# Cross-attention and a mixture of experts on one core: the empty visit to the experts' code is dropped, the last gates stand beside the places, and half of the hidden rounding moves to ScalarE

## Chip, cores and metric

The kernel runs on 1 core of one Trainium2 chip. The metric is the device time of one launch in microseconds (us); less is better.

## The reference

```python
# x (16, 224, 512); ctx (16, 750, 512); 16 heads of 32; 8 experts, hidden size 2048
q = layernorm(x) @ Wq.T * 32 ** -0.5;  k, v = ctx @ Wk.T, ctx @ Wv.T
x = x + (sigmoid(q k^T) v) @ Wo.T                     # per head; no softmax
z = layernorm(x).reshape(T, D)                        # T = 3584 tokens
probs = softmax(z @ W_sw + b_sw);  route = argmax(probs)
factor = pmax / stop_gradient(pmax)
pos = rank of the token among those of its expert;  keep = pos < T // 8   # capacity 448
h = gelu(buf[e] @ W1[e] + b1[e]);  y = h @ W2[e] + b2[e]
x = x + where(keep, y[route, pos], z * factor)
```

Everything is float32. The kernel gets near that precision on TensorE by splitting an operand into a rounded part (hi, type fp32r) and the remainder (lo), and adding three products: hi x hi, hi x lo, lo x hi.

## The kernel before, in words

**Attention.** The 16 batch rows are done one after the other (`body`, the first and the last written out, 14 in a loop). Each projects keys, values and queries, takes 24 score tiles through a sigmoid and multiplies them with the values. The output projection, second norm, routing and placing of row b-1 are spread through row b, so for the last row they stand alone at the end. That end is the passage from attention to the experts.

**The passage.** After the last `body`, PE runs `project_o` twice (L1369, L1370). DVE adds the residual and takes the norm with POOL's help (L1100 to L1107, `xn2`, which the profile calls xn). PE transposes the tokens (`turn`), ACT and DVE split them (`turned`), PE computes the router's logits (`route`), DVE picks the expert (`choose`), PE counts tokens ahead of each (`count`), and DVE makes the places (`place_tokens`) and the gates (`gates`). `spread_tokens` builds a one-hot matrix of the last row's tokens by slot, and PE adds these to rows gathered from memory (`first_inputs`). `keep_warm` is two matmuls whose result nobody reads.

**The experts.** For each of 8 experts the weights arrive in 8 chunks (512 KB of W1, 512 KB of W2) on SP's queue. ACT rounds each chunk to hi, DVE subtracts to get lo. PE computes two hidden tiles of 128 features by up to 448 slots per chunk (`hidden`, 24 matmuls) and, one chunk behind, adds their share of the output (`outputs`, 24 matmuls). Between them ACT applies the gelu from PSUM into `hid`, DVE rounds `hid` into `hid_hl[.., 0, ..]` and subtracts into `hid_hl[.., 1, ..]` (`split_hidden`). Every engine but PE does this for full width for every expert. PE alone looks at how many tokens an expert got (`loads`): with at most 112 it takes `steps_one`, which multiplies the unsplit float32 weights and `hid` (lines L1421 and L1434) for one tile of 112 slots; with at most 336 it takes `steps(e, 3)`, else `steps(e, 4)`. For this input the experts take, in order, 1, 4, 4, 3, 4, 4, 1 and 1 tiles. In `steps` PE waits for `h_lo` of DVE; in `steps_one` only for the gelu.

POOL gathers each expert's rows, adds the bias to the gathered residual in one long addition (L571) and scatters the results. SP's loads of chunk c wait for chunk c-4 to be split and used.

**The order on PE.** The experts' loop stands inside a loop of two stages. In stage 0, with a made-up load of 112 for one round, PE passes through the branches of `expert` and computes nothing: this is the empty visit. In stage 1 it runs `last_routes`, `first_inputs` and the 8 experts. The code of an expert is laid out as four tiles, three tiles, one tile, then the next expert's first hidden chunk and the turning of the outputs. The values for stage 0 are put into `loads` by three memsets at the start of DVE's program (L788); the real loads are copied by L1115, ahead of the last gates.

## Time and profile before

| | us |
|---|---|
| median of 3 runs | 1699.13 |
| lowest, highest | 1695.72, 1700.07 |
| profiled execution | 1704.18 |
| its span | 1702.5 |
| PE busy (matmuls) | 1637.5 (96%) |
| DVE busy | 772.9 (45%) |
| ACT busy | 773.2 (45%) |
| POOL busy | 312.5 (18%) |

The busy shares are means over stages with different limits. PE's 96% falls to 9 and 8 tenths in slices 28 to 30 of 40 (the passage) and to 7 and 5 tenths in the last two (two experts with one tile). Columns of a timeline row: start, duration, engine, line, operation, output and input with their shapes, count, and in brackets how long the engine had been idle and what released it. A chain row has start, duration, and what the last-ending chain of work was doing; "issue" is time in which the engine waited for nothing that the profile shows.

### The profile page before, as it was taken

To read this page: it belongs to the slowest core of one execution; us is meant where nothing else is said; L and a number is where in the kernel's file an instruction comes from. 1 tells how busy PE (TensorE), PEld (TensorE's weight loads), DVE (VectorE), ACT (ScalarE), POOL (GpSimd) and SP (SyncE) were. 2 spreads that over 40 slices of the span, in tenths; PEclk is the share of its full clock that TensorE was granted. 3 is DMA by queue.
4 is the path that set the end of the run, shared out by engine and by line. 5 is a ranking of instruction groups with operands and counts; after the bars stand their busy time and mean duration, and the time that the engine had idled before them with its cause. 6 is when DMAs were issued, how large, how long until landed. Compare 5 with 4: busy or idle time off the path is not lost.

```text
span 1702.5 us, 33444 instructions
## 1 busy us (share of the span) xinstructions
PE 1637.5 (96%) x11707; PEld 1401.0 (82%) x11708; DVE 772.9 (45%) x1581; ACT 773.2 (45%) x1167; POOL 312.5 (18%) x316
## 2 busy tenths in 40 slices
PE   7999999999999999999999999969899999999975
PEld 6888888888888888888888888846699999999853
DVE  5224334243342433424424234137745656655687
ACT  3634536345354463543634536345434344343554
POOL 0001011010110111101011011033332232413144
PEclk9999999999999999999999999989899999999987
DMA  8556574565655645547456464554444345434453
GB/s 228 133 125 135 128 168 107 135 129 132 157 117 130 147 113 152 134 118 165 106 139 137 125 171 103 101 189 129 152 137 142 135 137 171 154 113 134 158 176 107
DMA packets 102766, 236.99 MB, mean 139 GB/s; under 512 B 29403, under 2 KB 31835, under 8 KB 102608
## 3 DMA queue, kind: packets, MB, share of 16 engines
q1 hardware_dynamic: 89712, 208.15, 45.6%
q0 software_dynamic: 13024, 28.46, 7.0%
q8 instruction: 17, 0.28, 0.1%
q14 instruction: 13, 0.11, 0.0%
HBM read 127.58 MB, written 22.05 MB: 88 GB/s over the span
## 4 chain that ended last, share of the span: by engine, by line
PE 90%; DVE 4%; issue 2%; DMA 1%; POOL 0%; ACT 0%; SPq 0%; DVEq 0%; POOLq 0%; ACTq 0%
PE ps_four L1170 16%; PE ps_four L1145 15%; PE ps_four L1452 12%; PE ps_scores L1208 11%; PE ps_four L1226 9%; PE ps_scores L1475 5%; PE ps_scores L1484 5%; PE ps_four L1180 5%; PE ps_four L1188 5%; DVE w_hl L781 2%; PE ps_four L1237 2%; PE ps_four L1194 1%; DVE hid_hl L1063 1%; PE ps_four L1408 0%; DMA probs<-ctx_t 0%
## 5 line engine op out<-in xcount | busy, mean ns | idle before, releaser
L640 ACT ACTIVATE probs<-ps_scores 125x896 f32<-125x896 f32 x384 | 347.5, 919 | 141.4 <-PE ps_scores L1208 140.6
L1145 PE MATMUL ps_four<-ctx_hl,wk_hl 128*128 128x376 f32 x1488 | 300.2, 338 | 0.0
L1170 PE MATMUL ps_four<-wv_hl,ctx_hl 128*125 128x512 f32 x1152 | 272.5, 394 | 0.0
L1170 PEld LDWEIGHTS ps_four<-wv_hl,ctx_hl 128*125 128x125 f32 x1152 | 213.1, 185 | 52.8
L1145 PEld LDWEIGHTS ps_four<-ctx_hl,wk_hl 128*128 128x128 f32 x1488 | 246.9, 189 | 6.8 <-issue 5.4
L1208 PEld LDWEIGHTS ps_scores<-q_st,k_st 96*125 96x125 f32 x1536 | 203.1, 188 | 45.2 <-issue 34.3
L1208 PE MATMUL ps_scores<-q_st,k_st 96*125 96x224 f32 x1536 | 234.1, 280 | 2.9 <-DMA k_st<-kq_hl 1.7
L1452 PE MATMUL ps_four<-xs_hl,w_hl 128*128 128x448 f32 (+1 forms) x1032 | 213.0, 362 | 11.1 <-DVE xs_hl L781 11.1
L781 DVE TENSOR_TENSOR kq_hl<-ps_four,kq_hl 128x375 fp32r<-128x375 f32 x128 | 69.8, 548 | 334.0 <-ACT kq_hl L618 333.9
L1452 PEld LDWEIGHTS ps_four<-xs_hl,w_hl 128*128 128x128 f32 x1032 | 191.6, 191 | 27.4 <-DVE xs_hl L781 11.8
L781 DVE TENSOR_TENSOR w_hl<-w_raw,w_hl 128x1024 fp32r<-128x1024 f32 x128 | 163.1, 1314 | 102.0 <-ACT w_hl L712 99.1
L628 ACT COPY v_sb<-ps_four 125x512 f32<-125x512 f32 x96 | 56.4, 588 | 294.3 <-PE ps_four L1170 294.3
L1226 PE MATMUL ps_four<-probs,v_sb 125*32 125x224 f32 x3072 | 172.0, 357 | 0.1
L733 ACT ACTIVATE hid<-ps_four,b1s 128x448 f32<-128x448 f32 x128 | 79.5, 634 | 119.1 <-PE ps_four L1452 111.8
L1226 PEld LDWEIGHTS ps_four<-probs,v_sb 125*32 125x32 f32 x3072 | 86.6, 109 | 53.4 <-issue 15.3
L712 ACT CAST w_hl<-w_raw 128x1024 fp32r<-128x1024 f32 x64 | 67.5, 1055 | 126.9 <-PE ps_scores L1475 59.2
L618 ACT CAST kq_hl<-ps_four 128x375 fp32r<-128x375 f32 x128 | 60.5, 473 | 102.6 <-PE ps_four L1145 74.2
L1180 PE MATMUL ps_four<-tok_hl,wq_hl 128*128 128x224 f32 x768 | 99.9, 281 | 2.5 <-DVE tok_hl L781 2.5
L554 POOL DMA_INDIRECT out<-y_sb,tok x32 | 50.1, 1565 | 276.3 <-DVE y_sb L1074 269.6
L1475 PE MATMUL ps_scores<-hid_hl,w_hl 128*128 128x448 f32 (+1 forms) x480 | 96.2, 356 | 0.0
L1180 PEld LDWEIGHTS ps_four<-tok_hl,wq_hl 128*128 128x128 f32 x768 | 93.7, 197 | 2.7 <-DVE tok_hl L781 2.7
L1484 PE MATMUL ps_scores<-hid_hl,w_hl 128*128 128x448 f32 (+1 forms) x480 | 95.9, 355 | 0.0
(154 smaller groups left out, 1756.6 us busy)
## 6 DMA issues: line engine op xcount, KB each, us to landing
k_st<-kq_hl SPq DMA_DIRECT2D x762, 93.8 KB, 2.1
w_raw<-w SPq DMA_DIRECT2D x128, 512.0 KB, 4.5
q_st<-kq_hl SPq DMA_DIRECT2D x192, 112.0 KB
ctx_raw<-ctx_t SPq DMA_DIRECT2D x32, 375.0 KB, 4.6
x_in<-x SPq DMA_DIRECT2D x16, 448.0 KB, 3.9
x_res<-x SPq DMA_DIRECT2D x16, 448.0 KB, 4.3
xrows<-rows POOLq DMA_DIRECT2D x16, 448.0 KB, 3.7
out<-xn POOLq DMA_DIRECT2D x16, 448.0 KB, 8.8
```

Source lines behind the costliest of these rows:

```text
L640: nc.scalar.activation(probs[0:SP, i % PB].rearrange("p (a h) l -> p a (h l)", a=2), ps_s[0:SP, i % 2, :, 0:2 * L], ACT.Sigmoid).then_inc( ...
L733: nc.scalar.activation(hid[:, f % 4, :], ps_h[:, f % 4, 0:CAP], ACT.Gelu, bias=b1s[:, e, f:f + 1], scale=STRETCH).then_inc(gelu_done, 1)
L781: return v.tensor_tensor(dst, whole, hi.bitcast(F32), ALU.subtract)
L1145: last = mm(bank[:, 0:HALF + 1], w_hl["k"][:, a, k, g * P:(g + 1) * P], ctx_hl[:, c, k, h * (HALF - 1):h * (HALF - 1) + HALF + 1], start=( ...
L1170: last = mm(v_bank(b, t)[0:SP, :], ctx_hl[:, a, k, t * SP:(t + 1) * SP], w_hl["v"][:, c, k, :], start=(k == 0 and n == 0), stop=(k == KC - ...
L1180: last = mm(q_bank[i][:, part * L:(part + 1) * L], w_hl["q"][:, a, k, g * P:(g + 1) * P], tok_hl[:, c, k, :], start=(k == 0 and n == 0), s ...
L1188: last = mm(bank[0:TP, :], o_hl[:, a, g, i * TP:(i + 1) * TP], w_hl["o"][:, c, g, :], start=(g == 0 and n == 0), stop=(g == G - 1 and n == 2))
L1208: last = mm(ps_s[0:SP, i % 2, j // 2, (j % 2) * L:(j % 2 + 1) * L], k_st[0:96, g % 2, j, t * SP:(t + 1) * SP], q_st[0:96, j, g, :], start= ...
L1226: done = mm(o_out(g)[HD * j:HD * (j + 1), 0:L], v_sb[0:SP, t, HD * h:HD * (h + 1)], probs[0:SP, i % PB, j, :], start=(t == 0), stop=(t == ...
L1452: last = mm(ps_h[:, f % 4, 0:n_slots], w1_hl[:, c % 2, a, k, m * P:(m + 1) * P], xs_hl[:, d, k, 0:n_slots], start=(k == 0 and n == 0), sto ...
L1475: last = mm(out_rows, left, right, start=(first and n == 0), stop=(m == NF - 1 and n == 2), skip_group_check=True)
L1484: return mm(ps_y[:, i, 0:tiles * TP], w2_hl[:, 0, d, m, i * P:(i + 1) * P], hid_hl[:, m, a, 0:tiles * TP], start=start, stop=(m == NF - 1 ...
```

## The change

1. PE: the two stages are gone. Where stage 0 stood, PE runs six times `keep_warm(2)`, that is 12 matmuls of 448 columns, right behind the output projection. The code of an expert is laid out as one tile, four tiles, three tiles.
2. DVE: `place_tokens` and `gates` of the last row are one function, `place_and_gate`. Four gate operations come ahead of the wait for the counts, the others stand between operations of the places. `loads` is copied once, after `spread_tokens`, and PE waits for that copy ahead of `first_inputs`. The three memsets go.
3. ACT and DVE: for the even hidden tile of each chunk (f % 2 == 0) ACT applies the gelu twice, first into `hid_hl[.., 0, ..]`, which rounds it, then into `hid`. DVE's copy is left for odd tiles only.

```diff
@@ ACT, gelu @@
+                if f % NF == 0:
+                    nc.scalar.activation(hid_hl[:, f % 4, 0, :], ps_h[:, f % 4, 0:CAP], ACT.Gelu,
+                                         bias=b1s[:, e, f:f + 1],
+                                         scale=STRETCH).then_inc(h_hi, 1)
                 nc.scalar.activation(hid[:, f % 4, :], ps_h[:, f % 4, 0:CAP], ACT.Gelu,
@@ DVE, start @@
-            for place, number in ((0, TP), (2 * E, 1), (2 * E + 1, E)):
-                v.memset(loads[0:1, place:place + 1], number).then_inc(loads_ready, 1)
@@ DVE, new function @@
+            def place_and_gate(r, bank):
+
+                dve.wait_ge(router_sig, 2 * r + 2)
+                link(v.reciprocal(sgn[:], sgn[:]))
+                link.done()
+                link(v.tensor_tensor(prb[:], sgp[:], sgn[:], ALU.mult))
+                link.done()
+                link(v.tensor_reduce(tot, prb[:], AX_X, ALU.add))
+                link.done()
+                link(v.reciprocal(rtot, tot))
+                dve.wait_ge(pos_out, r + 1)
+                link.done()
...
+                link(v.tensor_tensor(posb[:], before, cum[:, None, :].broadcast_to([TP, NT, E]), ALU.add))
+                link(v.tensor_tensor(eoff[:], hot[:], base, ALU.mult))
+                link(v.tensor_tensor(prb[:], prb[:], wide(rtot), ALU.mult))
+                link.done()
+                v.tensor_tensor(cum[:], bank[0:TP, NT * E:(NT + 1) * E], cum[:], ALU.add).then_inc(counts_read, 1)
+                link(v.tensor_tensor(posb[:], posb[:], hot[:], ALU.mult))
+                link(v.tensor_reduce(eslot, eoff[:], AX_X, ALU.add))
+                link(v.tensor_reduce(pmax, prb[:], AX_X, ALU.max))
+                link.done()
+                link(v.tensor_reduce(pos, posb[:], AX_X, ALU.add))
+                link(v.reciprocal(rpmax, pmax))
+                link.done()
...
@@ DVE, split_hidden @@
-                if not (isinstance(e, int) and e == 0 and f < 4):
-
-                    dve.wait_ge(y_chunk, CH * e + f // 2 - 1)
-                v.tensor_copy(hid_hl[:, f % 4, 0, :], hid[:, f % 4, :]).then_inc(h_hi, 1)
-                dve.wait_ge(h_hi, FT * e + f + 1)
+                if f % NF:
+                    if not (isinstance(e, int) and e == 0 and f < 4):
+
+                        dve.wait_ge(y_chunk, CH * e + f // 2 - 1)
+                    v.tensor_copy(hid_hl[:, f % 4, 0, :], hid[:, f % 4, :]).then_inc(h_cast, 1)
+                    dve.wait_ge(h_cast, CH * e + f // NF + 1)
+                else:
+                    dve.wait_ge(h_hi, CH * e + f // NF + 1)
@@ DVE, the passage @@
-            place_tokens(B - 1, ps_c)
+            place_and_gate(B - 1, ps_c)
+            spread_tokens()
             dve.wait_ge(counts_read, B + 1)
-            v.tensor_copy(loads[0:1, E:2 * E], cum[0:1, :]).then_inc(loads_ready, 1)
-            gates(B - 1)
-            spread_tokens()
+            v.tensor_copy(loads[:], cum[0:1, :]).then_inc(loads_ready, 1)
@@ PE, the experts @@
+            def expert(e):
+
+
+                load = pe.value_load(loads[0:1, bass.ds(e, 1)])
+                with pe.If(load < TP + 1):
+                    steps_one(e)
+                with pe.Else():
+                    with pe.If(load > 3 * TP):
                         steps(e, NST)
+                    with pe.Else():
+                        steps(e, 3)
...
+            with pe.Fori(0, 6):
+                keep_warm(2)
+            last_routes()
+            pe.wait_ge(loads_ready, 1)
+            first_inputs()
+            with pe.Fori(0, E) as e:
+                expert(e)
```

The order of the instructions on PE behind the output projection, before (L1188 is the projection, L1194 the transposes of the tokens):

```order
L1188 MATMUL ps_four<-wo_hl,o_hl 112x512 x24
L1573 UNCONDITIONAL_BRANCH
L1574 COMPARE_AND_BRANCH
L1194 MATMUL ps_four<-cst,xn 128x112 x8
L1377 UNCONDITIONAL_BRANCH
```

and in the changed kernel (its lines are some 40 further on; L1295 is `keep_warm`):

```order
L1228 MATMUL ps_four<-wo_hl,o_hl 112x512 x24
L1608 UNCONDITIONAL_BRANCH
L1295 MATMUL ps_four<-o_hl 112x448 x2
L1608 REGISTER_ALU
L1608 COMPARE_AND_BRANCH
L1234 MATMUL ps_four<-cst,xn 128x112 x8
L1417 UNCONDITIONAL_BRANCH
```

The branch of the stage loop (L1574), which in its first turn led over the transposes and into the experts' code, is gone, and a loop of fillers stands there.

DVE between the one-hot rows of the chosen expert (hot) and the spread matrix (slot_of), before, from the end of the choice (posb, eoff, pos belong to the places, sgn, prb to the gates; red holds the small results):

```order
L885 TENSOR_TENSOR hot<-cand,red 112x16
L933 TENSOR_TENSOR posb<-ps_four,cum 112x16
...
L1115 CAST loads<-cum 1x8
L891 RECIPROCAL sgn<-sgn 112x16
L893 TENSOR_TENSOR prb<-sgp,sgn 112x16
L895 TENSOR_REDUCE red<-prb 112x2
L897 RECIPROCAL red<-red 112x2
L899 TENSOR_TENSOR prb<-prb,red 112x16
L901 TENSOR_REDUCE red<-prb 112x2
L903 RECIPROCAL red<-red 112x2
L905 TENSOR_TENSOR red<-red 112x2
L912 TENSOR_SCALAR slot_of<-slots,red 112x448 x2
```

and now:

```order
L887 TENSOR_TENSOR hot<-cand,red 112x16
L956 RECIPROCAL sgn<-sgn 112x16
L958 TENSOR_TENSOR prb<-sgp,sgn 112x16
L960 TENSOR_REDUCE red<-prb 112x2
L962 RECIPROCAL red<-red 112x2
L968 TENSOR_TENSOR posb<-ps_four,cum 112x16
L969 TENSOR_TENSOR eoff<-hot,cst 112x16
L970 TENSOR_TENSOR prb<-prb,red 112x16
L972 TENSOR_TENSOR cum<-ps_four,cum 112x8
...
L914 TENSOR_SCALAR slot_of<-slots,red 112x448 x2
L1157 CAST loads<-cum 1x8
```

The first four gate operations moved ahead of the places, the rest among them, and the copy of the loads moved from ahead of the gates to behind the spread.

ACT in the middle of an expert, one chunk, before (L705 and L712 round the weights) and now:

```order
L705 CAST w_hl<-w_raw 128x1024
L729 REGISTER_ALU
L733 ISA
L733 ACTIVATE hid<-ps_four,b1s 128x448
L729 REGISTER_ALU
L733 ISA
L733 ACTIVATE hid<-ps_four,b1s 128x448
L712 CAST w_hl<-w_raw 128x1024
```

```order
L705 CAST w_hl<-w_raw 128x1024
L729 REGISTER_ALU
L734 ISA
L734 ACTIVATE hid_hl<-ps_four,b1s 128x448
L737 ACTIVATE hid<-ps_four,b1s 128x448
L729 REGISTER_ALU
L737 ISA
L737 ACTIVATE hid<-ps_four,b1s 128x448
L712 CAST w_hl<-w_raw 128x1024
```

One activation per chunk is added; on DVE one cast per chunk is gone.

## Rows read from the trace of the kernel before

**Rows 1.** Busy time by stretch: busy us (instructions) per engine, PEclk, DMA share, GB/s

```profile
1155.78:1167.90 12.12, 10.59 (x38) 6.65 (x39) 7.76 (x17) 2.75 (x8) 4.50 (x4) 0.86 0.14 38
1176.30:1197.30 21.00, 21.00 (x121) 14.77 (x119) 20.72 (x25) 16.31 (x21) 14.02 (x8) 1.00 0.93 292
1256.00:1280.00 24.00, 24.00 (x121) 22.24 (x120) 12.52 (x18) 9.19 (x11) 0.32 (x1) 1.00 0.36 127
```

**Rows 2.** The chain of waits in order of time: start, us, what; the passage

```profile
1139.26 5.92 issue
1145.18 1.75 PE ps_four L1194 x8
```

**Rows 3.** DMA queues from 1138 to 1139 and from 1144 to 1145 us: packets, MB, share

```profile
q8 instruction: 1, 0.02, 5.8%
...
q8 instruction: 1, 0.02, 8.2%
```

**Rows 4.** The chain of waits in an attention row, at full clock

```profile
1031.37 1.54 PE ps_four L1237 x16
```

**Rows 5.** Timeline of the passage, DVE and PE

```profile
1148.08 2.35 DVE L781 TENSOR_TENSOR w_hl<-w_raw,w_hl 128x1024 fp32r<-128x1024 f32 x2
1148.22 3.24 PE L1237 MATMUL ps_four<-sw_hl,tok_hl 128*112 128x128 f32 x16
...
1151.50 0.17 DVE L871 TENSOR_TENSOR lg<-ps_four,bsw 112x16 f32<-112x16 f32 x1 [1.08 <-PE ps_four L1237]
...
1152.83 0.17 DVE L884 TENSOR_TENSOR hot<-cand,red 112x16 bf16<-112x16 f32 x1
...
1154.17 0.17 DVE L933 TENSOR_TENSOR posb<-ps_four,cum 112x16 f32<-112x16 f32 x1 [1.07 <-PE ps_four L1249]
...
1155.78 1.80 PE L1389 MATMUL ps_four<-cst,xs_in 112*128 112x112 f32 x16 [1.65 <-DVE loads L1115]
...
1157.34 0.94 DVE L912 TENSOR_SCALAR slot_of<-slots,red 112x448 f32<-112x448 f32 x2
...
1167.90 5.09 PE L1452 MATMUL ps_four<-xs_hl,w_hl 128*128 128x448 f32 x24 [1.53 <-DVE xs_hl L781]
```

**Rows 6.** Timeline of expert 0, DVE, one cycle

```profile
1186.23 2.35 DVE L781 TENSOR_TENSOR w_hl<-w_raw,w_hl 128x1024 fp32r<-128x1024 f32 x2
...
1188.50 0.39 DVE L1063 CAST hid_hl<-hid 128x448 fp32r<-128x448 f32 x1
1188.92 0.62 DVE L781 TENSOR_TENSOR hid_hl<-hid,hid_hl 128x448 fp32r<-128x448 f32 x1
...
1190.52 2.35 DVE L781 TENSOR_TENSOR w_hl<-w_raw,w_hl 128x1024 fp32r<-128x1024 f32 x2
```

**Rows 7.** Timeline of expert 0, ACT, one cycle (asked from 1183 us)

```profile
1182.48 0.63 ACT L733 ACTIVATE hid<-ps_four,b1s 128x448 f32<-128x448 f32 x1
1183.54 1.05 ACT L712 CAST w_hl<-w_raw 128x1024 fp32r<-128x1024 f32 x1 [0.44 <-issue]
...
1185.44 1.15 ACT L733 ACTIVATE hid<-ps_four,b1s 128x448 f32<-128x448 f32 x2
1187.03 1.05 ACT L712 CAST w_hl<-w_raw 128x1024 fp32r<-128x1024 f32 x1 [0.44 <-issue]
```

**Rows 8.** Timeline of expert 7, POOL's addition

```profile
1678.07 4.58 POOL L571 TENSOR_TENSOR res_b<-res,b_sb 112x2048 f32<-112x2048 f32 x1 [1.19 <-DMA res<-out,tok]
```

**Rows 9.** Timeline of PE, the first hidden chunk of experts 1 and 7

```profile
1210.31 7.45 PE L1452 MATMUL ps_four<-xs_hl,w_hl 128*128 128x448 f32 x24 [4.75 <-DVE xs_hl L781]
...
1647.60 7.27 PE L1452 MATMUL ps_four<-xs_hl,w_hl 128*128 128x448 f32 x24 [4.87 <-DVE xs_hl L781]
```

**Rows 10.** DMA queues from 995 to 1060 us, in an attention row

```profile
q1 hardware_dynamic: 3572, 7.61, 45.7%
q0 software_dynamic: 255, 0.91, 4.9%
```

**Rows 11.** DMA queues from 1146 to 1702 us, the last of them

```profile
q14 instruction: 6, 0.05, 0.0%
```

More of the change, by code:

```diff
@@ L252, in whole @@
         w1_hi, w1_lo, w2_hi, w2_lo = sem("w1_hi"), sem("w1_lo"), sem("w2_hi"), sem("w2_lo")
-        h_out, gelu_done, h_hi, h_lo = sem("h_out"), sem("gelu_done"), sem("h_hi"), sem("h_lo")
+        h_out, gelu_done, h_hi, h_cast, h_lo = sem("h_out"), sem("gelu_done"), sem("h_hi"), sem("h_cast"), sem("h_lo")
         y_chunk, y_ready = sem("y_chunk"), sem("y_ready")
@@ L949, in place_tokens @@
                 link(v.tensor_scalar(token, token, float(L), None, ALU.add))
+            def place_and_gate(r, bank):
[9 more added lines that the diff above has]
+                link.done()
+                bank = bank[:, 2 * L:512]
+                before = bank[0:TP, 0:NT * E].rearrange("p (i e) -> p i e", e=E)
+                dve.wait_ge(counts_read, r + 1)
+                link(v.tensor_tensor(posb[:], before, cum[:, None, :].broadcast_to([TP, NT, E]), ALU.add))
[10 more added lines that the diff above has]
+                link.done()
+                link(v.tensor_scalar(spare, pos, float(CAP), NOWHERE, ALU.is_ge, ALU.mult))
+                link(v.tensor_scalar(dropped, pos, float(CAP), 1.0, ALU.is_ge, ALU.mult))
+                link(v.tensor_tensor(position, pos, eslot, ALU.add))
+                link(v.tensor_tensor(factor, pmax, rpmax, ALU.mult))
+                link.done()
+                dve.wait_ge(numbered, 16 * NT * r + 16)
+                v.tensor_tensor(slot_i[:], position, spare, ALU.add).then_inc(placed, 1)
+                v.tensor_copy(tok_i[:], token).then_inc(placed, 1)
             def finish(r):
@@ L1548, in steps_one @@
                     outputs_whole(e, 3, half)
-            def expert(e, stage):
-                load = pe.value_load(loads[0:1, bass.ds(stage * E + e, 1)])
-                with pe.If(load > 3 * TP):
-                    with pe.If(stage > 0):
-                        steps(e, NST)
-                with pe.Else():
-                    with pe.If(load > TP):
-                        with pe.If(stage > 0):
-                            steps(e, 3)
-                    with pe.Else():
-                        with pe.If(stage > 0):
-                            steps_one(e)
-                with pe.If(stage > 0):
-                    with pe.If(e < E - 1):
-                        hidden(e + 1, 0)
-                    with pe.If(load > TP):
-                        turn_outputs(e, NST)
-                    with pe.Else():
-                        turn_outputs(e, 1)
-            pe.wait_ge(loads_ready, 3)
-            with pe.Fori(0, 2) as stage:
-                with pe.If(stage > 0):
-                    last_routes()
-                    pe.wait_ge(loads_ready, 4)
-                    first_inputs()
-                rounds = pe.value_load(loads[0:1, bass.ds(2 * E + stage, 1)], min_val=1, max_val=E)
-                with pe.Fori(0, rounds) as e:
-                    expert(e, stage)
+            def expert(e):
[4 more added lines that the diff above has]
+                    with pe.If(load > 3 * TP):
+                        steps(e, NST)
+                    with pe.Else():
+                        steps(e, 3)
+                with pe.If(e < E - 1):
+                    hidden(e + 1, 0)
+                with pe.If(load < TP + 1):
+                    turn_outputs(e, 1)
+                with pe.Else():
+                    turn_outputs(e, NST)
+            with pe.Fori(0, 6):
[5 more added lines that the diff above has]
+                expert(e)
 def cross_attention_experts(nc, x, ctx_t, wq_t, wk_t, wv_t, wo_t, w_sw, b_sw, w1, b1, w2, b2, consts, out):
@@ L1587, in cross_attention_experts @@
     out_rows = out.rearrange("b l d -> (b l) d")
-    with nc.sbuf_tensor("loads", [1, 2 * sh.E + 2], I32) as loads:
+    with nc.sbuf_tensor("loads", [1, sh.E], I32) as loads:
         whole(nc, sh, x, ctx_t, wk_t, wv_t, wq_t, wo_t, w_sw, b_sw, w1, w2, b1, b2, consts, table, xrows, loads, out_rows)
```

## Prediction

> **What bounds the kernel now.** I read the busy shares by stretch first, then the chain of waits in order of time, then the timeline where the chain leaves TensorE. In the attention stage and in the experts with three or four tiles TensorE never rests: from 1256 to 1280 us it is busy 24.00 of 24.00 us, while DVE works 12.5 and ACT 9.2 [rows 1]. Nothing moved onto ACT or off DVE can change those stretches. What is left lies in two kinds of places. One is the passage from attention to the experts, 1129.5 to 1167.9 us, a chain of small steps over PE, ACT, DVE and POOL at TensorE's lower clock for part of it. The other is the experts with one tile: number 0 (1172 to 1210 us) and the last two (1606 us to the end). There PE needs little (its fp32 matmuls on unsplit weights), but DVE still splits every weight chunk and every hidden chunk in full width, and DVE is busy 20.72 of 21.00 us [rows 1].
>
> In the passage the chain holds 5.92 us put down to issue: the normalized tokens are ready at 1139.26 and the first transpose starts at 1145.18 [rows 2]. This is the empty visit. It jumps over the code of four, three and one tiles, and the instruction queue q8 fetches 16 KB pieces meanwhile: one each near 1138, 1141 and 1144 us, the first and last shown [rows 3], some 3.2 us apart (6.4 for two steps at most).
>
> **Term A, the passage.** After the output projection the changed PE runs 12 fillers of 448 columns, at 0.20 us each by 121 matmuls in 24.00 us [rows 1], 2.4 us in all; they end near 1137.8, before the tokens (1139.26), so they cost nothing. What covers them is the norm on DVE and POOL. No jump past unloaded code is left there: the code is straight up to the first expert, and that expert's own code now comes next.
> - The second transpose can start at 1139.3. Eight took 1.75 at the lower clock [rows 2], so four at full clock 0.44; from the end of the transposes (1145.18 + 1.75 = 1146.93) to the routing matmuls at 1148.22 [rows 5] ACT and DVE took 1.3. So routing starts at 1141.0, 7.2 earlier, and takes 1.54 at full clock [rows 4] where it took 3.24: logits at 1142.6.
> - But DVE has 2.35 us of weight splitting queued between the token split and the routing choice [rows 5]. It hid under slow routing; now it ends at 1143.4 and the choice starts then, 8.1 earlier than 1151.50. This is what is late next.
> - From choice to the one-hot rows is 1.5 (1151.50 to 1153.00). Four gate operations now stand before the places. In the old order eight of them, strictly one behind the other, filled the 1.7 us from the last count copy to the spread at 1157.34 [rows 5], so 0.21 each: four end 2.4 after the choice, at 1145.9. The counting matmuls, which fillers at half clock had delayed to 1154.1, are done by then. Before, the places started 2.67 after the choice, so the four cost nothing.
> - The merged tail has 13 operations in four groups, each group some 0.17 plus 0.08 per further one, with 0.03 between: 1.5 us; the two copies 0.24; the two spreads 0.94 [rows 5]; the copy of the loads 0.15. Spreads end at 1148.6 (before 1158.28), the loads are there at 1148.8.
> - PE waits for the loads before it turns the gathered rows. Before, that started at 1155.78 [rows 5], since the loads came ahead of the gates; now it starts 6.9 earlier only, though the spreads are 9.7 earlier. So the transposes and six fillers, partly hidden before, stand behind the loads: this gives back 2.8 us. PE then has an idle 3.4 us before them.
> - [...] I take **7.5**, nearer the low end, because the new idle stretch invites a fall.
> Moving the loads' three start-up memsets away is worth nothing: the first transfers cover them.
>
> **Term B, even hidden chunks rounded on ACT.** In expert 0 a DVE cycle (two weight splits, then copy and subtract twice) is 1190.52 - 1186.23 = 4.29 us, and a copy with its gap is 1188.92 - 1188.50 = 0.42 [rows 6]. PE's cycle there is 3.49, the distance of ACT's weight copies that wait for it, 1183.54 and 1187.03 [rows 7]. ACT pays a second gelu: two back to back take 1.15 and one 0.63, so 0.52 more per cycle, and it had 0.44 idle: its cycle becomes 3.57 [rows 7]. So DVE stays the slowest at 3.87, and every cycle is 0.42 shorter. Seven even copies lie between 1175 and 1208 us, 2.9 us; bounds 0 (ACT's longer turn takes it all) and 2.9. I take **2.3**, since PE's and ACT's cycles are close below.
>
> In expert 6 the copies before 1628 gain nothing: DVE waits there for weights whose load stood behind the token table. Three copies follow before the last hidden matmuls at 1647.60; DVE also gets further before GpSimd's addition blocks it. Bounds 0.4 (one copy behind the block) and 2.5; I take **1.7**. In expert 7 the same block runs from 1678.07 for 4.58 us [rows 8], and its time hangs on expert 6's results, not on DVE. Three even copies behind it are 1.3; being further ahead at 1678 may add one copy and one subtract, 1.0. Bounds 0.4 and 3.5; I take **2.0**. The end itself follows DVE's last results, which stand behind that work.
>
> In the five full experts 40 more gelus of 0.52 go beside PE work, with ACT busy 9.2 of 24 us [rows 1]: nothing. If that cover went, they would cost 21 us.
>
> **Term C, code at the first use.** Expert 0 ends with a jump over the four- and three-tile code, which the empty visit had loaded. One piece must come: 3.2 us [rows 3]. PE reaches the jump about when the last outputs of expert 0 are issued, and next it would wait 4.75 us for DVE anyway, before the matmuls at 1210.31 [rows 9]. Cost 0, at most 1.3.
>
> Sum: 7.5 + 2.3 + 1.7 + 2.0 = **13.5 us**. The profiled execution took 1704.18 (span 1702.5), 5 above the median of the three runs, so it would come to 1690.7; from the median of 1699.13 the forecast is **1685.6**.
>
> [...] The attention loop holds 469 matmuls, each with its weight load, so over 900 instructions, and runs 14 times; in one of its last turns, 995 to 1060 us, only q1 and q0 have rows, and the instruction queue moves nothing [rows 10]. [...]
>
> **Rivals.**
> 1. Only the passage gains. ACT's double gelus, or PE's cycle, use up what DVE saves. For it: ACT's slack of 0.44 is smaller than the added 0.52 [rows 7]. Against: DVE is 0.8 above PE. Time 1699.1 - 7.5 = 1691.6. Chance 0.17.
> 2. The clock gives more. TensorE runs the first matmuls of experts 1 and 7 in 7.45 and 7.27 us, at the lower clock, after idle of 4.8 us, where 24 x 0.20 = 4.8 is usual [rows 1, 9]. If DVE's lead shortens the idle enough, 2.5 us come back at each. Time 1685.6 - 5 = 1680.6. Chance 0.17.
> 3. Little gain: the passage's 5.9 us return as a wait elsewhere (POOL's gathers, the loads), 4 us or less stay: 1696. Chance 0.06.
> 4. Slower: code is fetched anew at the jumps between pieces. The code of one, four and three tiles spreads over three to four pieces, so each of experts 1 to 7 makes two far jumps, 14 x 3.2 = 45 us: 1685.6 + 45 = 1731. It decides from 13.5 / 3.2, that is five uncovered fetches. Against it: no fetch in the attention loop [rows 10], and after 1146 us q8 has no row, only q14, though the present loop jumps in the same way [rows 11]. Chance 0.03.
> The change not doing what it says is excluded by the order of the instructions, which shows each part.
>
> **How the numbers follow.** Forecast 0.57. The likeliest time is 1685.6. Low: all upper bounds and one clock gain, 8.6 + 2.9 + 2.5 + 3.5 + 2.5 = 20, 1679.1. High: 6.9 in the passage and nothing sure behind it, 1692.5. Beyond lie rivals 3 and 4 and part of 1 and 2. A difference of 0.3% (5.1 us) is what a measurement of this kernel can tell from none: faster 0.91 (forecast, rivals 1 and 2), same 0.06, slower 0.03.
>
> **What would show it.** Right: no issue wait before the first transpose, which starts near 1139; routing in about 1.6 us; hidden matmuls of expert 0 at 1159.3 to 1161; DVE cycles of 3.9 us in expert 0; pairs of gelus of 1.15 followed by a third; one or two q8 fetches between 1150 and 1205. Wrong: a DVE cycle still at 4.2 with ACT never idle (rival 1), issue waits behind each expert (rival 4), or PE waiting for gathered rows instead of the loads (rival 3).

## The result and the profile after

| | before | changed |
|---|---|---|
| median, us | 1697.77 (1695.72 to 1702.09, 7 runs) | 1687.47 (1683.47 to 1691.08, 7 runs) |
| ratio | | 0.9938, 95% interval 0.9921 to 0.9955 |
| profiled execution, us | 1704.18 (span 1702.5) | 1689.84 (span 1688.2) |
| DVE busy, instructions | 772.9 us, 1581 | 748.0 us, 1513 |
| ACT busy, instructions | 773.2 us, 1167 | 805.0 us, 1231 |
| mean granted clock | 0.981 | 0.987 |

The change gains 10.5 us by the ratio (7.6 to 13.4); 13.5 were forecast: 1685.6, where the changed kernel took 1687.5. The timeline of the changed kernel in the passage (start us, us, engine, line, operation, tiles; in brackets the idle time before and what ended it), to be read beside [rows 5]:

```profile
1132.34 5.79 PE L1228 MATMUL ps_four<-wo_hl,o_hl 128*112 128x512 f32 x24 [0.98 <-DVE o_hl L785]
1137.97 2.58 PE L1295 MATMUL ps_four<-o_hl 128*112 128x448 f32 x12
1141.65 1.06 PE L1234 MATMUL ps_four<-cst,xn 112*128 112x112 f32 x8 [1.09 <-DVE xn L858]
...
1143.93 2.35 DVE L785 TENSOR_TENSOR w_hl<-w_raw,w_hl 128x1024 fp32r<-128x1024 f32 x2
1144.06 1.79 PE L1277 MATMUL ps_four<-sw_hl,tok_hl 128*112 128x128 f32 x16 [0.55 <-DVE tok_hl L785]
...
1146.19 0.17 DVE L873 TENSOR_TENSOR lg<-ps_four,bsw 112x16 f32<-112x16 f32 x1
...
1148.64 0.17 DVE L968 TENSOR_TENSOR posb<-ps_four,cum 112x16 f32<-112x16 f32 x1
1150.29 0.93 DVE L914 TENSOR_SCALAR slot_of<-slots,red 112x448 f32<-112x448 f32 x2
1151.13 0.15 DVE L1157 CAST loads<-cum 1x8 int32<-1x8 f32 x1
...
1151.34 3.25 PE L1429 MATMUL ps_four<-cst,xs_in 112*128 112x112 f32 x16 [3.17 <-DVE loads L1157]
1154.27 2.56 PE L1295 MATMUL ps_scores<-o_hl 128*112 128x448 f32 x6
1156.62 6.22 PE L1436 MATMUL ps_four<-slot_of,xn 112*128 112x448 f32 x16
```

The first transpose waits for the tokens now, for 1.09 us, and not 5.92 for code [rows 2]; routing takes 1.79 instead of 3.24. Then PE idles 3.17 us for the loads, and the transposes behind that take 3.25, where the same 16 took 1.80 before [rows 5]. The windows of the two stretches (busy us and instructions of PE, PEld, DVE, ACT, POOL; then the granted clock, the DMA share, GB/s) show the clock there:

```profile
1145.00:1151.30 6.30, 2.54 (x20) 1.94 (x19) 5.76 (x34) 2.01 (x5) 2.07 (x3) 0.89 0.02 3
1151.30:1157.00 5.70, 5.66 (x23) 5.12 (x24) 0.77 (x2) 0.00 (x0) 4.36 (x4) 0.53 0.10 25
```

PE was busy 2.54 of 6.30 us, and over the next 5.7 us, with PE busy again, the granted clock is 0.53: 0.50 from 1151.30 to 1156.50 us. Over the 1.80 us that the transposes took before it was 0.94.

In expert 0 DVE's cycle and ACT's (answers to [rows 6] and [rows 7]):

```profile
1178.11 2.35 DVE L785 TENSOR_TENSOR w_hl<-w_raw,w_hl 128x1024 fp32r<-128x1024 f32 x2
1178.42 0.63 ACT L734 ACTIVATE hid_hl<-ps_four,b1s 128x448 fp32r<-128x448 f32 x1
1178.95 1.15 ACT L737 ACTIVATE hid<-ps_four,b1s 128x448 f32<-128x448 f32 x2
...
1180.38 0.62 DVE L785 TENSOR_TENSOR hid_hl<-hid,hid_hl 128x448 fp32r<-128x448 f32 x1
1180.91 0.39 DVE L1102 CAST hid_hl<-hid 128x448 fp32r<-128x448 f32 x1
...
1181.88 2.35 DVE L785 TENSOR_TENSOR w_hl<-w_raw,w_hl 128x1024 fp32r<-128x1024 f32 x2
1181.92 0.63 ACT L734 ACTIVATE hid_hl<-ps_four,b1s 128x448 fp32r<-128x448 f32 x1
```

DVE's cycle is 1181.88 - 1178.11 = 3.77 us (4.29 before), ACT's 3.50. The first hidden chunks of experts 1 and 7, and POOL's addition in expert 7 (to [rows 9] and [rows 8]):

```profile
1203.98 6.68 PE L1492 MATMUL ps_four<-xs_hl,w_hl 128*128 128x448 f32 x24 [2.31 <-DVE xs_hl L785]
...
1638.04 5.42 PE L1492 MATMUL ps_four<-xs_hl,w_hl 128*128 128x448 f32 x24
...
1667.06 5.16 POOL L571 TENSOR_TENSOR res_b<-res,b_sb 112x2048 f32<-112x2048 f32 x1 [1.19 <-DMA res<-out,tok]
```

The lower clock cost 7.27 - 5.42 = 1.85 us less at expert 7 (0.68 granted over the 7.27 us, 1.00 over the 5.42), where PE no longer idles right before it. The DMA queues of the changed kernel, from 1150 to 1165, from 1176 to 1200 and from 1200 to 1206 us, show one, two and one code pieces; between 1136 and 1150 there is none, nor after 1206:

```profile
q8 instruction: 1, 0.02, 0.4%
...
q8 instruction: 2, 0.03, 0.5%
...
q8 instruction: 1, 0.02, 1.2%
```

That is four pieces behind the projection, as many as before, and 17 in the whole run in both kernels. The change saves no fetch. It moves the four from 1134 to 1146 us, most of that PE's wait, to places where PE shows no wait for code.

To compare the profiles I cut each at the same five starts on the timeline: the output projection, the first full-width hidden matmuls of experts 0, 1, 6 and 7 (L1452 before, L1492 after), and DVE's last y_sb. Lengths in us; the kernels of the experiments are explained below:

| | passage | expert 0 | experts 1 to 5 | expert 6 | expert 7 | ratio of times |
|---|---|---|---|---|---|---|
| before | 38.35 | 42.41 | 389.00 | 48.29 | 44.10 | 1 |
| changed | 32.03 | 39.61 | 388.14 | 45.92 | 39.32 | 0.9938 |
| old gelus (e1) | 32.26 | 42.43 | 388.76 | 46.51 | 43.32 | 0.9966 |
| gelus alone (e2) | 35.49 | 39.65 | 386.75 | 45.83 | 39.67 | 0.9950 |
| gates apart (e3) | 30.83 | 39.62 | 388.15 | 46.17 | 38.81 | 0.9921 |
| visit alone (e4) | 29.58 | 42.10 | 388.70 | 46.18 | 42.03 | 0.9962 |
| wait late (e5) | 29.07 | 39.59 | 386.60 | 47.04 | 38.80 | 0.9908 |
| no fillers (e6) | 32.50 | 39.59 | 388.16 | 46.41 | 41.73 | 0.9937 |
| old code order (e7) | 32.31 | 42.22 | 388.90 | 46.23 | 39.00 | 0.9965 |
| apart, no wait (e8) | 27.84 | 39.59 | 386.58 | 46.70 | 39.00 | 0.9917 |
| all gelus twice (e9) | 31.86 | 39.39 | 386.60 | 51.94 | 40.67 | 0.9973 |
| merged, no wait (e10) | 26.71 | 39.60 | 388.84 | 46.21 | 39.00 | 0.9885 |
| split later (e11) | 26.43 | 39.06 | 386.59 | 46.11 | 39.10 | 0.9890 |
| with a gap (e12) | 32.20 | 40.26 | 388.16 | 46.07 | 37.41 | 0.9932 |

Three readings of this table matter. First, the stages of the change sum to 17.1 us less than before, while the medians differ by 10.3. The profiles account for it: the output projection, behind unchanged code, starts anywhere from 1127.38 to 1134.41 us (1129.55 before, 1132.34 changed, which takes 2.8 off the gain of the span), and the execution profiled before was 6.4 us above its kernel's median, the changed one only 2.4 above, another 4.0. So the row of before is a slow example, and a sum over one pair of profiles is not finer than some us.

Second, a stage moves by up to 3 us with the clock that its first matmuls are granted. 389.00 and 386.75 for experts 1 to 5 are a first chunk of 7.45 us at 0.66 granted and one of 5.12 us at 1.00. The passage of e2 has the code of before and takes 35.49 us, 2.9 less: its routing takes 2.50 us (0.69 granted) instead of 3.24 (0.50), and from the transposes of the gathered rows to the hidden matmuls it takes 10.50 us at a granted clock of 1.00, where before took 12.12 at 0.86 [rows 1]:

```profile
1148.74 2.50 PE L1244 MATMUL ps_four<-sw_hl,tok_hl 128*112 128x128 f32 x16
1154.92 1.75 PE L1396 MATMUL ps_four<-cst,xs_in 112*128 112x112 f32 x16 [1.66 <-DVE loads L1122]
```

Third, expert 7 becomes steady once its first chunk is taken off. The rest is 36.83 or 36.84 us in the three kernels with the old gelus (before, e1, e4) and 33.7 to 33.9 in the nine with the even tiles rounded on ACT. The first chunk itself took 5.11 to 7.86 us, 5.19 in e4 with the old gelus (1.00 granted) and 7.86 in e6 with the new (0.62). So the double gelus are worth 2.9 us there, and the clock of the chunk can't be booked to them.

Differences between two kernels' ratios are given below in us of 1697.8; with intervals of 0.0013 to 0.0017 on each, one is known to some 3.5 to 4 us.

### The profile page after: what moved, and what is told of

Its sections match the earlier page's. It is cut to its first block, busy times and chain, and to the rows that moved or that the text cites. A ratio compares the mean times of both kernels' runs of the same rounds, so it can differ in the third digit from the quotient of the medians.

```text
span 1688.2 us, 33413 instructions
## 1 busy us (share of the span) xinstructions
PE 1634.8 (97%) x11719; PEld 1398.6 (83%) x11720; DVE 748.0 (44%) x1513; ACT 805.0 (48%) x1231; POOL 313.7 (19%) x316
## 4 chain that ended last, share of the span: by engine, by line
PE 90%; DVE 4%; DMA 2%; issue 2%; SPq 1%; POOL 1%; ACT 0%; DVEq 0%; POOLq 0%; ACTq 0%
PE ps_four L1210 16%; PE ps_four L1185 15%; PE ps_four L1492 12%; PE ps_scores L1248 11%; PE ps_four L1266 9%; PE ps_scores L1515 5%; PE ps_scores L1524 5%; PE ps_four L1228 5%; PE ps_four L1220 5%; DVE w_hl L785 2%; PE ps_four L1277 1%; PE ps_four L1234 1%; SPq L349 1%; PE ps_four L1448 1%; DMA k_st<-kq_hl 1%
## 5 line engine op out<-in xcount | busy, mean ns | idle before, releaser
L785 DVE TENSOR_TENSOR w_hl<-w_raw,w_hl 128x1024 fp32r<-128x1024 f32 x128 | 182.0, 1462 | 104.8 <-ACT w_hl L712 101.9
L1492 PE MATMUL ps_four<-xs_hl,w_hl 128*128 128x448 f32 (+1 forms) x1032 | 210.3, 359 | 3.8 <-DVE xs_hl L785 3.8
L1492 PEld LDWEIGHTS ps_four<-xs_hl,w_hl 128*128 128x128 f32 x1032 | 189.2, 189 | 19.3 <-DVE xs_hl L785 3.5
L712 ACT CAST w_hl<-w_raw 128x1024 fp32r<-128x1024 f32 x64 | 67.5, 1055 | 119.9 <-PE ps_scores L1515 59.3
```

Source lines behind the costliest of these rows:

```text
L785: return v.tensor_tensor(dst, whole, hi.bitcast(F32), ALU.subtract)
L1492: last = mm(ps_h[:, f % 4, 0:n_slots], w1_hl[:, c % 2, a, k, m * P:(m + 1) * P], xs_hl[:, d, k, 0:n_slots], start=(k == 0 and n == 0), sto ...
```

## Experiments

**One part undone, one part alone.** In e1 the changed kernel has its gelus as before; e2 is the kernel before with this part alone:

```diff
-                if f % NF == 0:
-                    nc.scalar.activation(hid_hl[:, f % 4, 0, :], ps_h[:, f % 4, 0:CAP], ACT.Gelu, ...).then_inc(h_hi, 1)
```

> The changed kernel with the hidden chunks rounded as before (every bf16 copy on DVE, one gelu per chunk on ACT); visit, code order, fillers and gates as changed. Theory T (the two parts add: the passage gives about 6, DVE's relief in the one-tile experts gives the rest, 4 to 7 us): 1692 to 1694 where the changed kernel takes 1687.5 and the one before 1697.8, with DVE cycles in expert 0 back at 4.3 and the first hidden matmuls of expert 7 back at over 7 us. Rival P (the passage gives all, the double gelus are used up by ACT's or PE's cycle): 1687 to 1689, no difference from the changed kernel. Rival D (the passage gives nothing lasting, the relief gives all): 1697.

> The kernel before with the double gelus alone (empty visit, code order, gates as before). Theory T: 4 to 7 us faster than before (1691 to 1694), cycles of 3.9 us in expert 0, and nothing in experts 1 to 5. Rival P: no difference from before (1697.8). Rival S (the 40 more gelus in the full experts are not covered there): slower than before by up to 20 us, since 40 x 0.52.

e1: 1692.81 us, ratio 0.9966 (0.9953 to 0.9979), so 4.8 slower than the changed kernel and 5.8 faster than before. e2: 1689.81 us, ratio 0.9950 (0.9937 to 0.9963), so 8.5 faster than before, above the 4 to 7 expected. Rivals P, D and S fall: both parts count. Alone they sum to 5.8 + 8.5 = 14.3 us against 10.5 for both together, a gap that the intervals still allow. The 40 more gelus in the full experts cost nothing there (386.75 us). The stages agree in where: expert 0 is 42.1 to 42.4 us without the double gelus and 39.6 with them, expert 7 is 2.9 shorter behind its first chunk. That chunk took 6.48 us in e1, not over 7 as expected. Part of e2's lead over e1 is the first chunk of expert 1, which e1 ran behind 7.49 us of idle and e2 without one:

```profile
1206.86 7.28 PE L1485 MATMUL ps_four<-xs_hl,w_hl 128*128 128x448 f32 x24 [7.49 <-DVE xs_hl L781]
```

```profile
1205.07 5.12 PE L1459 MATMUL ps_four<-xs_hl,w_hl 128*128 128x448 f32 x24
```

**Gates apart (e3), visit alone (e4).** e3 is the changed kernel with the tail of the passage in the old order; e4 has the old gelus as well:

```diff
-            place_and_gate(B - 1, ps_c)
-            spread_tokens()
+            place_tokens(B - 1, ps_c)
             dve.wait_ge(counts_read, B + 1)
             v.tensor_copy(loads[:], cum[0:1, :]).then_inc(loads_ready, 1)
+            gates(B - 1)
+            spread_tokens()
```

> The changed kernel with places, copy of the loads, gates, spreads in the old order (eight gate operations one behind the other, behind the loads). Theory T (PE stands behind the loads, not behind the spreads): the loads come 1.2 to 1.5 us earlier, spreads about 1.5 later but still hidden under the transposes and fillers; 0.5 to 1.5 us faster than the changed kernel, so 1686 to 1687. Rival M (merging the gates is a gain): 1.5 to 3 us slower than the changed kernel, 1689 to 1690.5.

> The kernel before with only the empty visit replaced by the new code order and the 12 fillers; gates and gelus as before. Theory T: 6 to 8 us faster than before (1690 to 1692), no issue wait ahead of the transposes of the last routing. Rival F (the fetches come back at the first use of the code): 0 to 3 us faster than before, with PE issue waits near the first experts' branches.

e3: 1684.53 us, ratio 0.9921 (0.9907 to 0.9935). e4: 1692.01 us, ratio 0.9962 (0.9949 to 0.9975), 6.5 faster than before, as theory T had it; rival F falls. e3 was no slower than the change, which speaks against rival M (1.5 to 3 us slower); by the times it is 2.9 faster, less than the two intervals can tell. Its timeline shows the mechanism:

```profile
1141.24 0.17 DVE L873 TENSOR_TENSOR lg<-ps_four,bsw 112x16 f32<-112x16 f32 x1
...
1144.87 3.25 PE L1430 MATMUL ps_four<-cst,xs_in 112*128 112x112 f32 x16 [1.65 <-DVE loads L1156]
1146.42 0.93 DVE L914 TENSOR_SCALAR slot_of<-slots,red 112x448 f32<-112x448 f32 x2
...
1150.15 6.54 PE L1437 MATMUL ps_four<-slot_of,xn 112*128 112x448 f32 x16
```

From the choice to PE's transposes it takes 3.63 us here and 1151.34 - 1146.19 = 5.15 in the changed kernel, 1.5 more. 0.4 of it are the four gate operations ahead of the places, which start 2.01 us behind the choice here and 2.45 there. The spreads end 6.1 behind the choice instead of 5.0, but nobody waits for them: PE takes them up 2.8 us after they end. The merging put its gain where there was slack and its price, the loads behind the spreads, on the path.

**PE's wait for the loads (e5).** The experts' first branch alone reads the loads; the transposes need the read counts only:

```diff
-            pe.wait_ge(loads_ready, 1)
             first_inputs()
+            pe.wait_ge(loads_ready, 1)
```

> The changed kernel with one line moved on PE: its wait for the loads stands behind the turning of the gathered rows, which needs only the read counts. Theory W (PE stands behind the loads copy, itself behind the spreads): the transposes start 2.15 earlier (behind the cum addition, 1149.19 in the changed kernel's profile, against 1151.34), hidden matmuls of expert 0 2 us earlier; 2 us faster than the changed kernel, 1685.5, ratio to before 0.9925. Rival Q (the spreads bound it, so the wait costs nothing): 1687.5, ratio 0.9938.

1682.03 us, ratio 0.9908 (0.9894 to 0.9923): 5.1 faster than the changed kernel from one line moved, where 2 were expected. Its timeline:

```profile
1148.24 0.17 DVE L873 TENSOR_TENSOR lg<-ps_four,bsw 112x16 f32<-112x16 f32 x1
1151.06 0.17 DVE L972 TENSOR_TENSOR cum<-ps_four,cum 112x8 f32<-112x8 f32 x1
1151.37 2.88 PE L1429 MATMUL ps_four<-cst,xs_in 112*128 112x112 f32 x16 [1.16 <-DVE cum L972]
```

The idle stretch is 1.16 instead of 3.17 us, the start 3.13 behind the choice instead of 5.15, and the passage 3.0 shorter. Of these 2.0 are idle and 0.9 the clock (the transposes 2.88 at 0.57 granted instead of 3.25 at 0.50, the six fillers 2.01 instead of 2.56). The first chunk of expert 1 gives 1.5 more (386.60 against 388.14), expert 6 was 1.1 longer, and the rest of the 5.1 is within the scatter. Rival Q falls.

**The fillers (e6).** Without the 12 fillers behind the projection:

> The changed kernel without the 12 fillers behind the output projection. Theory C (they cost nothing and hold the clock): PE idles some 3.7 us before the token transposes, the granted clock falls, the routing takes 3.2 instead of 1.8 and outlasts DVE's 2.35 us weight split: 1 to 3 us slower, 1688.5 to 1690.5. Rival N (the fillers do nothing, since the routing hides behind the split and the clock falls later anyway): 1687.5 within 0.5.

1687.07 us, ratio 0.9937 (0.9923 to 0.9951): no difference, as rival N had it, though 1 us, the low end of theory C's 1 to 3, is finer than the times can tell. The routing does run at the lower clock (0.50 granted over its 3.25 us, 1.00 over the 1.79 of the changed kernel), as theory C had it, and the choice waits for it:

```profile
1139.85 1.06 PE L1234 MATMUL ps_four<-cst,xn 112*128 112x112 f32 x8 [3.50 <-DVE xn L858]
1142.26 3.25 PE L1277 MATMUL ps_four<-sw_hl,tok_hl 128*112 128x128 f32 x16 [0.44 <-DVE tok_hl L785]
...
1145.55 0.17 DVE L873 TENSOR_TENSOR lg<-ps_four,bsw 112x16 f32<-112x16 f32 x1 [1.07 <-PE ps_four L1277]
...
1150.94 2.58 PE L1429 MATMUL ps_four<-cst,xs_in 112*128 112x112 f32 x16 [2.73 <-DVE loads L1157]
```

The choice comes 15.00 us behind the projection's start and not 13.85. But the transposes behind the loads' wait then take 2.58 (0.64 granted) instead of 3.25 (0.50), and the passage is 0.5 longer in all. So the 12 fillers bought 0.5 us at most here, with PE idle later in the passage in both kernels.

**The order of the code (e7).** Four, three, one tiles again, without the empty visit:

> The changed kernel with the experts' code in the old order, four, three, one, and no empty visit. Theory O (the order keeps far jumps away while expert 0 is short of time): PE waits for one to two pieces at 3.2 us each at the first branch, near 1170, of which its lead over DVE takes up part: 2 to 5 us slower than the changed kernel, 1689.5 to 1692.5. Rival Z (DVE's work in expert 0 hides that wait as well): 1687.5 within 0.7, and only dropping the visit mattered.

1691.92 us, ratio 0.9965 (0.9952 to 0.9979): 4.6 slower than the changed kernel, theory O. PE waits at the first branch, and the DMA queues have a piece of code each in 1165 to 1170 and in 1170 to 1176 us:

```profile
1172.11 2.03 PE L1461 MATMUL ps_four<-xs_one,w_raw 128*128 128x112 f32 x16 [2.36 <-issue]
```

```profile
q8 instruction: 1, 0.02, 1.2%
...
q8 instruction: 1, 0.02, 1.1%
```

Expert 0 takes 42.22 instead of 39.61: all of the 2.4 us wait comes through. e7 is no faster by the times than e2 (0.9950), which keeps the visit and the old gates, and its passage and expert 0 together take 74.53 us, e2's 75.14. So with the gates merged, dropping the visit showed no gain without the code that is used first placed directly behind; with the gates apart this was not run.

**The tail put together (e8, e10, e11).** In e8 and e10 the late wait is joined by moving the 6 fillers from behind the transposes to behind the counting matmuls; e8 has the gates apart, e10 merged as in the change; e11 is e10 with two weight splits moved behind the spreads.

```diff
                 count(r, ps_c)
+                with pe.Fori(0, 3):
+                    keep_warm(2)
...
-                with pe.Fori(0, 3):
-                    keep_warm(2, ps_y[:, 3, :])
                 pe.wait_ge(spread, NT)
```

> The changed kernel with gates in the old order behind the places, PE's wait for the loads behind the turning of the gathered rows, and the 6 fillers behind that turning moved to behind the counting matmuls. Theory W+C: transposes start 1.2 earlier than with the gates apart alone, the clock holds there (1.7 instead of 3.25 us), and the gathering matmuls start as soon as the spreads are there, 2.8 us earlier than with the gates apart alone: 3 us faster than that (1684.5), 1681.5 to 1682.5, ratio to before 0.990. Rival H (the clock falls in any case, later): 1683 to 1684.5, as with the gates apart alone.

> The changed kernel (gates beside places kept) with PE's wait for the loads behind the turning, and the 6 fillers behind it moved to behind the counting matmuls. Theory W+C: the stretch from the choice to the spreads' end is 5.0 instead of 6.1 us with the gates apart, so the gathering matmuls start up to 1.1 us earlier after the choice than in the run with the gates apart; passage 27 to 27.9 us, 1680.5 to 1682. Rival X (merging delays the read counts, and the transposes bound the start): passage 28 to 28.6, 1682 to 1683.

> The same with the two weight splits of chunk 1 (2.35 us on DVE) moved from ahead of the choice to behind the spreads and the loads, where DVE idles 4 us for the gathered rows. Theory: the choice starts when the logits are there, 0.3 us earlier, and nothing else moves: passage 0.3 shorter than without this move, the time within 0.5 of it. Rival: the splits now delay ACT's or DVE's start in expert 0, 1 to 2 us slower.

e8: 1682.08 us, ratio 0.9917 (0.9900 to 0.9934). e10: 1680.30 us, ratio 0.9885 (0.9869 to 0.9900). e11: 1680.42 us, ratio 0.9890 (0.9875 to 0.9905). The timeline of e10:

```profile
1142.72 0.17 DVE L873 TENSOR_TENSOR lg<-ps_four,bsw 112x16 f32<-112x16 f32 x1
1144.55 1.45 PE L1295 MATMUL ps_four<-o_hl 128*112 128x448 f32 x6
...
1145.97 1.69 PE L1431 MATMUL ps_four<-cst,xs_in 112*128 112x112 f32 x16
...
1147.80 6.28 PE L1436 MATMUL ps_four<-slot_of,xn 112*128 112x448 f32 x16
1155.61 5.09 PE L1492 MATMUL ps_four<-xs_hl,w_hl 128*128 128x448 f32 x24 [1.53 <-DVE xs_hl L785]
```

The transposes take 1.69 us, at a granted clock of 1.00, behind fillers and without idle; the gathering starts 5.08 us behind the choice, as the spreads end (10.43 in the changed kernel). The passage is 26.71 us, 5.3 shorter, and the whole 9.0 faster than the change by the times, beyond both intervals. The other stages sum to 0.7 us more than the changed kernel's, so what the times show beyond the passage is not found in them. Rival H falls (e8's transposes take 1.70), and with PE no longer behind the loads merging the gates is a gain. In e8 PE does wait for the spreads:

```profile
1149.42 6.28 PE L1437 MATMUL ps_four<-slot_of,xn 112*128 112x448 f32 x16 [1.36 <-DVE slot_of L914]
```

e8's passage is 27.84, 1.1 longer than e10's, as expected, and rival X falls; by the ratios e10 leads by 5.4, which is more than that difference explains, by the medians by 1.8. e11 starts the choice as its logits arrive, gains 0.3 in the passage (1130.93 to 1157.36, 26.43 us), and no time that can be measured. e10 and e11 are the fastest of all kernels run, e10 19.5 us below the kernel before.

**More of the same: all gelus twice (e9), and a gap (e12).**

```diff
-                if f % NF == 0:
-                    nc.scalar.activation(hid_hl...
+                nc.scalar.activation(hid_hl...
...
+                if f % NF:
+                    v.memset(mx, 0.0).then_inc(h_cast, 1)
+                    dve.wait_ge(h_cast, CH * e + f // NF + 1)
```

The lines from the memset on are in e12 only.

> The changed kernel with every hidden chunk rounded on ACT (two gelus each, no bf16 copy left on DVE). Theory A (in the one-tile experts the slowest engine sets the cycle): DVE's cycle would be 3.87 - 0.42 = 3.45, ACT's 3.57 + 0.52 = 4.09 in expert 0, so ACT becomes the bound: expert 0 takes 1.5 us longer than the 39.6 of the changed kernel, expert 7 some 1 longer, 2 to 3 us slower than it, ratio to before 0.9955. Rival L (DVE's work is the whole limit): another 2 to 4 us faster, ratio 0.9915. The full experts show nothing in either, since ACT has room.

> The run with all gelus twice, plus one memset of 112 x 2 on DVE and a wait for it ahead of every second hidden subtract: some 0.2 to 0.25 us of DVE per cycle and a place at which DVE drains. Theory G (GpSimd's scatter of results, 13.26 us in that run and 3.54 in the changed kernel, stands still while DVE's subtracts of two SBUF operands run back to back, and gets on where DVE drains): the second scatter of expert 5's results falls to 3 to 5 us, expert 6 from 51.9 to 46 to 47 us, the whole 3 to 6 us faster than with all gelus twice (1694.7), ratio to before 0.994 to 0.9955, and what is left beside the changed kernel is ACT's cycle, 1 us or so. Rival T (the scatter collides with weight transfers that start at the same time, DVE has no part): still 10 us or more, 1694 to 1696.

e9: 1694.72 us, ratio 0.9973 (0.9957 to 0.9989), 5.9 slower than the changed kernel. Theory A has the sign but not the place: expert 0 takes 39.39, no longer than the changed kernel's 39.61. Expert 6 takes 51.94 instead of 45.92. The timeline of e9 at the start of expert 6, DVE and POOL:

```profile
1596.25 2.35 DVE L784 TENSOR_TENSOR w_hl<-w_raw,w_hl 128x1024 fp32r<-128x1024 f32 x2
1596.74 13.26 POOL L554 DMA_INDIRECT out<-y_sb,tok  x1 [0.30 <-issue]
...
1608.55 1.29 DVE L784 TENSOR_TENSOR hid_hl<-hid,hid_hl 128x448 fp32r<-128x448 f32 x2
1610.14 1.23 DVE L784 TENSOR_TENSOR w_hl<-w_raw,w_hl 128x1024 fp32r<-128x1024 f32 x1 [0.31 <-ACT w_hl L712]
```

GpSimd's second scatter of results takes 13.26 us (3.54 in the changed kernel) and ends at 1610.00, 0.83 us behind the first rest of DVE, 0.04 us at 1609.17 between the two subtracts of the row at 1608.55. The weights of expert 6 stand behind it by way of the token table (SP loads the table at 1616.28 and the weights from 1617.17), and PE waits 9.85 us for them. In expert 7 the same scatter takes 13.32 us, and the stage behind its first chunk is 35.56 us instead of 33.90. In e12, the same stretch:

```profile
1599.57 2.35 DVE L784 TENSOR_TENSOR w_hl<-w_raw,w_hl 128x1024 fp32r<-128x1024 f32 x2
1600.06 3.23 POOL L554 DMA_INDIRECT out<-y_sb,tok  x1 [0.31 <-issue]
1601.84 0.62 DVE L784 TENSOR_TENSOR hid_hl<-hid,hid_hl 128x448 fp32r<-128x448 f32 x1
1602.41 0.06 DVE L1099 MEMSET red<- 112x2 f32 x1
1602.52 0.63 DVE L784 TENSOR_TENSOR hid_hl<-hid,hid_hl 128x448 fp32r<-128x448 f32 x1
```

e12: 1686.41 us, ratio 0.9932 (0.9919 to 0.9946): 7.0 faster than e9 by added work, as theory G had it (3 to 6), with the scatters at 3.23 and 3.30, expert 6 at 46.07 and expert 7 at 37.41. Rival T falls, for SP starts the same two pairs of weight transfers 0.4 and 3.9 us behind the scatter's start (0.5 and 4.0 in e9).

## Why the prediction held, and where not

**The empty visit and term A.** Right in kind: no issue wait, the choice 8.1 us earlier counted from the projection (1151.50 - 1129.55 = 21.95 against 13.85), exactly as worked out; the transposes of the gathered rows 7.2 earlier (forecast 6.9). Wrong is the last step, which took the 6.9 as the least gain, and with it the 7.5: from those transposes to the hidden matmuls it takes 1164.37 - 1151.34 = 13.03 us, not the 12.12 of before. The clock lost is (1 - 0.53) x 5.70 = 2.7 us of it, where before it was (1 - 0.86) x 12.12 = 1.7 [rows 1]; the 1.0 between them is the loss. No run shows the 7.5 or the 8.6 that the low end of the range takes from the passage, both estimates; what the runs show is the same stretch at 1.00 granted throughout, 10.50 us in e2, 1.6 less than 12.12, so 6.9 + 1.6 = 8.5 at the full clock. The passage of the changed kernel gains 6.3, below the 6.9, and against e2's passage at the better clock only 3.5; by the times dropping the visit and merging the gates gave 5.8 (e1, 3.6 to 8.0). The idle stretch had been seen (3.4 forecast, 3.17 measured); its price was left out of the 6.9, and the 7.5 leaned the other way. Rival 3, 4 us or less from the whole change, falls with the result (7.6 at least).

**"So the four cost nothing."** True against this profile of before (2.45 us from choice to places against 2.67), but the 2.67 held a wait for counts that fillers at the lower clock (0.50 granted from 1151 to 1153 us) had delayed. With the clock up and the gates behind, the places start 2.0 us after the choice (e2, e3, e8), so the four cost 0.4. What the text called giving back 2.8 us is the larger price: PE behind the loads. It was booked but not questioned; e3, e5 and e10 show that it was avoidable, and in e10 worth 5.3 us of the passage with the clock.

**Fillers at no cost.** Right (they end 1.1 us before the tokens), and e6 adds that they earn 0.5 us of the passage at most.

**Term B.** Expert 0 gained 2.80 (forecast 2.3, bound 2.9), by cycles 0.3 to 0.5 shorter, and DVE stayed the slowest (3.77 against ACT's 3.50), so rival 1 fell (e1, e2). The 2.4 of expert 6 (forecast 1.7, bound 2.5) looks as forecast and is mostly luck: 1.9 of it comes before PE's wait for the weights ends, 28.85 us behind the stage's start before and 26.94 now, but 27.07 and 26.64 in e1 and e4 with the old gelus. Behind that wait the gain is 0.5, and 1.2 at most in the other kernels with half of the gelus doubled (19.44 before, 18.98 now, 18.21 the shortest). Expert 7 is too low in the forecast, 2.0 against 2.9 behind its first chunk, within the bound of 3.5. The addition on POOL came 0.4 later behind the previous results, and from its start to the last results it takes 1677.36 - 1667.06 = 10.30 us instead of 13.63: before, the addition stopped DVE at the first copy behind the fifth pair of splits since those results (the copy at 1678.22 us takes 4.69 instead of 0.39), now in the sixth pair (6.67 instead of 2.35), so 3.3 gained where 2.3 at most was counted. The other 1.85 of the stage's 4.8 is the clock of the first chunk. That is rival 2 by half at expert 7 and by 0.8 us at expert 1, but e4 got the fast chunk at expert 7 without the double gelus and e6 did not get it with them, so in this pair of profiles it is luck too.

**Term C and rival 4.** Four pieces came behind 1150 us, where one or two were forecast. The one between 1200 and 1206 us, where expert 0 ends, cost nothing that shows (PE waits for DVE there), and no fetch follows 1206. e7 prices what the order avoids: a jump at the start of expert 0 costs 2.4 us of waiting and 4.6 in the time. In the whole run 17 pieces of 16 KB came on q8, before and after, none in a turn of the attention loop [rows 10] and, in the changed kernel, none between 1206 us and the end, through the far jumps of experts 1 to 7. Rival 4, with a fetch at each of 14 such jumps, falls.

**The sum.** The forecast of 13.5 lies just beyond the interval of the 10.5 measured (7.6 to 13.4). Its kind is right, the passage and the three experts with one tile; its terms were low in expert 7 and expert 0, high in expert 6, and high in the passage, where the clock behind the new idle stretch had no price of its own. That these errors partly cancel is luck. The range's upper end, 1692.5, is also 0.3 above what 1699.1 - 6.9 gives.

## What to carry to other kernels

Let an engine wait for what its next instruction reads and no earlier: one wait ahead of work that did not need it cost 2.0 us of idle, and 0.9 us more by the lower clock behind it. A reordering that shortens a chain pays only if its end is what someone waits for; look at which of its products is taken up first. When a dry run over code is dropped, look where the code is fetched instead (four pieces behind the projection here, with the visit and without): place what is used first directly behind, and measure a single jump (2.4 us of waiting in e7). Before a gain is booked from two profiles, look at a second profile of the same code: here two of them differ by 2.9 us in the passage alone.

## What was not expected of the hardware

In these traces the scatter by GpSimd's indirect DMA instruction did not end while DVE ran subtracts of two SBUF operands back to back: for expert 5's results it takes 13.26 us in e9, 12.4 of them through unbroken DVE work, and 3.23 in e12, with a memset of 0.06 us in each cycle and the wait for it, some 0.05 us of rest. The other runs bear it out. The second scatter of results of each of experts 0 to 6 starts under DVE's weight splits, 98 scatters in the 14 kernels' profiles, and every one ends 0.82 to 0.84 us behind the first rest of DVE since its start, whether it takes 2.98 or 13.32 us; a rest of 0.03 us was enough. Offloading one more DVE operation removed the rests that had let it through: in the changed kernel DVE rests for 0.03 us behind its copy, and the scatter takes 3.54 us. The first scatter of those results in e9, beside unbroken DVE additions with one operand in PSUM, takes 0.98 us.

GpSimd's addition does the reverse to DVE, before [rows 8] and after. Before, the copy at 1678.22 us, under the addition, takes 4.69 instead of 0.39 us. In the changed kernel the weight splits that start 0.42 us ahead of the addition, at 1666.64 us, take 6.67 instead of 2.35.

The same addition answers why e9's expert 0 was no longer than the changed kernel's, though DVE's cycle there followed ACT's 3.96 us. In both kernels the addition holds one pair of weight splits (6.55 us from 1187.02 in e9, 6.68 from 1189.84 in the changed kernel). Counted from the stage's start, e9's DVE comes out of it 0.6 us later (1193.49 - 1160.77 = 32.72 against 1196.45 - 1164.37 = 32.08), and then no longer waits for ACT and has two copies of 0.42 us fewer to do. That ACT catches up during the hold is read from these rows; no run was made to test it.
